# Products of zeros at launch, and a list of its own for ScalarE in the last eight slots of a four-layer sequence kernel

## The chip, the cores and the metric

The kernel runs on one core of a Trainium2 chip. The metric is the device time of one execution in microseconds (us); lower is better. Engines are called by the profile's names: PE is TensorE (PEld its weight loads), DVE is VectorE, ACT is ScalarE, POOL is GpSimd, SP is SyncE, which here issues all DMAs.

## What is computed

Four layers with residuals over a batch of 64 sequences of 64 steps and width 256, all in float32:

```python
x = x + rnn(x, h0=cond)          # h = tanh(h @ Wh + x_t @ Wx + b), 64 steps one after the other
x = x + attention(x, ax=cond)    # 16 heads; each step looks at itself, its two neighbours and one relay
x = x + lstm(x, h0=cond)         # a = x_t @ Wx + b + h @ Wh; i, f, o = sigmoid(...), g = tanh(...)
                                 # c = f * c + i * g; h = o * tanh(c)
x = x + rnn(x, h0=cond)          # second tanh layer
```

## The kernel before

The program is a pipeline over 80 **slots**. In slot s the first RNN makes its step s, the keys of step s-2 are projected, scores come at s-4, the mix of values at s-6, the output projection from slot 10 on, the LSTM's input projection ("gate inputs", `GATE_X`) of number v = s-12, the LSTM step t = s-14, and the second RNN its step s-16. Each engine has one list of instructions, written out in Python in the order in which it takes them; semaphores join the lists. Nothing is reordered at run time.

The last slots have little in them. From slot 72 on the attention is done. What is left is the end of the gate inputs (v = 60 to 63, slots 72 to 75), of the LSTM (t = 58 to 63, slots 72 to 77) and of the second RNN (to slot 79).

In such a slot PE runs, in order: the RNN's hidden product (`rnn_step`, L816), the LSTM's hidden product (`lstm_step`, L838, four f32 products into `ps_lstm`), the transpose of the RNN's result (L827), the gate inputs (`project_gates`, six products into `ps_k`, L859 to L861), the transpose of the LSTM's new h (`turn_lstm`, L845), and the input products of the next slot's RNN (L809). ACT runs: the RNN's tanh (L385), the seed of `ps_rnn` (L397), in even v the split of x (L416), the LSTM's gates (L454), the copy of the RNN's h (L445), tanh of the cell (L458), then `keep_gate_x` (L434), `seed_gates` (L411), `keep_h2` (L463) and `seed_gate_x` (L425). DVE computes the cell between L454 and L458 and the new h behind it (L624 to L635).

The gate inputs are projected for two steps at once, half of the gate columns at a time. `ps_k` then holds two steps in its partitions 0 to 63 and 64 to 127, and `keep_gate_x` copies each to its own place of `gate_x`. Even v gives the first half of both steps (the lower partitions of `gate_x`), odd v the second half. `seed_gates(t)` copies a complete step into `ps_lstm`, onto which `lstm_step(t)` then accumulates. `keep_h2` brings the transposed h out of PSUM to `h2`, the other operand of `lstm_step`. So the next LSTM step waits for both `seed_gates` and `keep_h2`.

At launch SP issues the loads one after the other (identity, biases, x, RNN weights, h0, the condition, then 1 MB weight blocks). PE waits for `ld_first` (identity, RNN weights, h0, condition) and begins with a product that marks the bank `ps_rnn` as begun (`prime`, L793). DVE's three memsets (`rows`, `score`, `cell`) end in the semaphore `zeroed`. The weights come in f32 and are split by ACT and DVE in slots 0 to 4 (L494 and L606), each when its load has landed. All loads have fixed places in SP's list.

Of the kernel before, what the change touches and what calls it, by code (L numbers as in the profile page):

```python
# [5 lines left out]
N, T, D = 64, 64, 256  # L6
HEADS, HEAD_DIM = 16, 64
E = HEADS * HEAD_DIM
P = 128
# [21 lines left out]
GATE_X = 12  # L31
LSTM = 14
RNN3 = 16
SLOTS = T + RNN3

def sequence_stack_kernel(nc, x_in, cond_in, cond2_in, gate_bias_in, rnn_bias_in, rnn_half_bias_in, q_bias_in, k_bias_in, v_bias_in, out_bias_in,
                          identity_in, rnn0_in, rnn3_in, lstm_x_in, lstm_h_in, wq_in, wk_in, wv_in, wo_in, out):
    f32, f32r = mybir.dt.float32, mybir.dt.float32r  # L40
    ALU, ACT, AX = mybir.AluOpType, mybir.ActivationFunctionType, mybir.AxisListType

    ctx = ExitStack()
    with ctx:
        def sb(name, shape, dt=f32):
            return ctx.enter_context(nc.sbuf_tensor(name, [P, *shape], dt))

        def bank(name):
            return ctx.enter_context(nc.psum_tensor(name, [P, 512], f32))

        def sem(name):
            return ctx.enter_context(nc.semaphore(name))
# [45 lines left out]
        rows = sb("rows", [D])  # L98
# [5 lines left out]
        gate_x = sb("gate_x", [3, G])  # L104
# [19 lines left out]
        def wo_by_k(a):  # L124
            return a[:].rearrange("p (k f) c -> p k (f c)", k=KT)

        ps_q, ps_k, ps_lstm, ps_rnn = bank("ps_q"), bank("ps_k"), bank("ps_lstm"), bank("ps_rnn")
        ps_hid, ps_att, ps_o, ps_w = bank("ps_hid"), bank("ps_att"), bank("ps_o"), bank("ps_w")
# [9 lines left out]
        primed, zeroed = sem("primed"), sem("zeroed")  # L138
        rnn_seeded, q_seeded, gate_seeded = sem("rnn_seeded"), sem("q_seeded"), sem("gate_seeded")
# [5 lines left out]
        x2_hi_done, x2_lo_done, gate_x_seeded, gate_x_mm, gate_x_kept = (  # L145
            sem(n) for n in ("x2_hi_done", "x2_lo_done", "gate_x_seeded", "gate_x_mm", "gate_x_kept"))
# [17 lines left out]
        lstm_mm, gates_done, forgot, gained, cell_done, tanh_c, new_h_done, turned, h2_done = (  # L164
            sem(n) for n in ("lstm_mm", "gates_done", "forgot", "gained", "cell_done", "tanh_c", "new_h_done",
                             "turned", "h2_done"))
        stored = [sem("stored0"), sem("stored1")]

        def wait(eng, semaphore, value):
            if value > 0:  # L170
                eng.wait_ge(semaphore, value)

        def step_of(slot, offset):
            t = slot - offset
            return t if 0 <= t < T else None
# [5 lines left out]
        def pair_columns(i):  # L181
            return columns(2 * i, 2)

        def pair_ended(slot):

            i, s = divmod(slot, 2)
            return i if s == 1 and i < PAIRS else None
# [19 lines left out]
        def width(slot):  # L207
            return D if alone(slot) is None else P
# [16 lines left out]
        def _(sp):  # L225
# [56 lines left out]
            sp.dma_start(hid[:, (RNN3 + 1) % 2, :, N:2 * N], cond_in).then_inc(ld_rnn3, 16)  # L282
            for slot in range(SLOTS + 2):
                u = step_of(slot, KEYS)
# [28 lines left out]
        def _(pool):  # L313
# [46 lines left out]

            for slot in range(SLOTS):
                i = pair_ended(slot)
# [16 lines left out]
        def _(act):  # L379
            def rnn_tanh_step(slot):  # L380
                if slot == 0:
                    act.wait_ge(zeroed, 1)
                act.wait_ge(rnn_mm, slot + 1)
                w = width(slot)
                nc.scalar.activation(rows[:, 0:w], ps_rnn[:, 0:w], ACT.Tanh).then_inc(rnn_tanh, 1)  # L385

            def seed_rnn(slot):

                if slot == 0:
                    act.wait_ge(primed, 1)  # L390
                    act.wait_ge(ld_half_bias, 16)
                if slot == RNN3:
                    act.wait_ge(ld_bias, 16)
                wait(act, rnn_tanh, slot)
                l = alone(slot)
                b = rnn_bias[:] if l is None else rnn_half_bias[:, l]
                nc.scalar.activation(ps_rnn[:, 0:width(slot)], b, ACT.Copy).then_inc(rnn_seeded, 1)  # L397

            def seed_queries(u):
                if u == 0:  # L400
                    act.wait_ge(primed, 2)
                    act.wait_ge(ld_q_bias, 16)
                wait(act, prod_done, u)
                nc.scalar.activation(ps_q[:], q_bias[:, u % 2], ACT.Copy).then_inc(q_seeded, 1)  # L404

            def seed_gates(t):
# [3 lines left out]
                wait(act, gates_done, t)  # L410
                nc.scalar.activation(ps_lstm[:], gate_x[:, t % 3], ACT.Copy).then_inc(gate_seeded, 1)  # L411

            def split_x2(i):
                act.wait_ge(x2_done, i // 2 + 1)
                wait(act, gate_x_mm, 2 * i)
                nc.scalar.activation(x2_hi[:], X[:, :, pair_columns(i)], ACT.Copy).then_inc(x2_hi_done, 1)  # L416
# [102 lines left out]
            def double_wh():  # L519
# [3 lines left out]
                    last = nc.scalar.activation(g, g, ACT.Copy, scale=2.0)  # L523
                last.then_inc(wh_doubled, 1)

            def double_gate_bias():
                act.wait_ge(ld_gate_bias, 16)
                g = gate_bias[:, :, 2 * P:3 * P]
                nc.scalar.activation(g, g, ACT.Copy, scale=2.0).then_inc(gate_bias_doubled, 1)

            seed_rnn(0)
            for slot in range(SLOTS):
                rnn_tanh_step(slot)
                if slot + 1 < SLOTS:
                    seed_rnn(slot + 1)
                v = step_of(slot, GATE_X)
                pair_begins = v is not None and v % 2 == 0
                if pair_begins and slot >= T:
                    split_x2(v // 2)
                u = step_of(slot, SCORES)  # L540
                if u is not None:
                    seed_queries(u)
                u = step_of(slot, MIX)
                if u is not None and u % 2 == 0:
                    exponentials(u // 2)
                t = step_of(slot, LSTM)
                if t is not None:
                    lstm_gates(t)
                if pair_begins and slot < T:
                    split_x2(v // 2)  # L550
                keep_hidden(slot)
                if slot == 0:
                    for k in range(KT):
                        split_w(wk_hi[:, k], stage_k[:, k], ld_wk, wk_hi_done)
                if slot == 2:
                    for k in range(KT):
                        split_w(wq_hi[:, k], stage_q[:, k], ld_wq, wq_hi_done)
                if slot == 3:
                    split_w(wo_by_k(wo_hi)[:, 0], stage_o[0], ld_wo, wo_hi_done, KT)
                if slot == 4:  # L560
                    split_w(wo_by_k(wo_hi)[:, 1], stage_o[1], ld_wo, wo_hi_done, KT)
                if slot == 4:
                    split_wx(0)
                if t is not None:
                    lstm_tanh_c(t)
                u = step_of(slot, KEYS)
                if u is not None:
                    keep_keys(u)
                v = step_of(slot, GATE_X)
                if v is not None and u is not None:  # L570
                    seed_gate_x(v)
                i = pair_ended(slot)
                if i is not None:
                    split_xd(i)
                u = step_of(slot, TURN)
                if u is not None:
                    split_att(u)
                if v is not None:
                    keep_gate_x(v)
                v = step_of(slot, LSTM - 1)  # L580
                if v is not None:
                    seed_gates(v)
                if t is not None:
                    keep_h2(t)
                v = step_of(slot + 1, GATE_X)
                if v is not None and step_of(slot + 1, KEYS) is None:
                    seed_gate_x(v)
                i = pair_ended(slot)
                if i is not None:
                    split_q(i)  # L590
                if slot == 4:
                    split_wx(1)
                    keep_relay_turned()
                if slot == 5:
                    keep_relay_rows()
                if slot == 6:
                    keep_relay_out()
                if slot == 10:
                    double_wh()
                    double_gate_bias()  # L600

        @block.vector
        def _(dve):
# [132 lines left out]
            nc.vector.memset(cell[:], 0.0).then_inc(zeroed, 1)  # L736
            for slot in range(SLOTS):
                v = step_of(slot, GATE_X)
# [51 lines left out]
        def _(pe):  # L790
# [138 lines left out]
            def project_out(c, h):  # L929
# [12 lines left out]
                                     start=(f == 0 and m == 0), stop=(f == F - 1))  # L942
                last.then_inc(o_mm, 1)

            pe.wait_ge(ld_first, 64)
            prime(ps_rnn[:, 0:D], identity[:], rnn_w[0][:, 0, 0])
            rnn_inputs(0)
            for slot in range(SLOTS):
                rnn_step(slot)
                t = step_of(slot, LSTM)  # L950
# [28 lines left out]
                v = step_of(slot, GATE_X)  # L979
# [62 lines left out]
```

## Time and profile before

| | |
|---|---|
| median of 3 runs | 744.02 us (743.98 to 744.42) |
| the profiled execution: its time | 744.87 us |
| its span (first to last instruction) | 743.1 us |
| TensorE's granted clock, mean | 0.987 |
| busy share PE, PEld, DVE, ACT, POOL | 93%, 63%, 79%, 60%, 57% |

Times in the trace are counted from the start of the span, in us. A granted clock of 1.00 is 2.4 GHz, 0.50 is 1.2 GHz. In the timeline a row is a run of equal instructions: start, time to the end of the last, engine, line, operation, what it writes and reads, and how many; in brackets how long the engine sat idle before it and what ended that. Two instructions may overlap by their latency, so start to start is often the better measure than the duration.

### The profile page before, as it was taken

The numbers are of one execution on the slowest core, as the hardware profiler recorded it, in microseconds if no ns is written. First come the engines' busy times: TensorE is split into PE (matmuls) and PEld (weight loads), VectorE is DVE, ScalarE is ACT, GpSimd is POOL, SyncE is SP. The second block draws the span as 40 slices with busy tenths as digits, with TensorE's granted clock in tenths as the row PEclk, the third lists the DMA queues.
The fourth block names the chain that finished last, engine by engine and source line by source line (L and its number), as shares of the span: only waits on it lengthen the run. The fifth ranks groups of instructions, "written<-read, shape, count | busy, mean of one in ns | idle before, by whom it ended". The sixth has DMA issues, their size and how long they took to land.

```text
span 743.1 us, 12936 instructions
## 1 busy us (share of the span) xinstructions
PE 688.1 (93%) x4217; PEld 471.5 (63%) x4217; DVE 587.9 (79%) x966; ACT 446.5 (60%) x1026; POOL 420.1 (57%) x452
## 2 busy tenths in 40 slices
PE   5867989999999999999999999999999999897985
PEld 2555757676666767676766767676766667564543
DVE  2679998988889897988888897988888897886221
ACT  3634365756666675757666665757566665655562
POOL 1138766755666565666566565765566675556001
PEclk9999999999999999999999999999999999999996
DMA  8932111111111121211111120212111111200000
GB/s 289 304 98 68 29 36 23 29 30 40 35 42 44 22 57 22 57 30 50 30 37 44 36 51 16 57 30 57 23 36 44 43 29 22 51 15 2 14 15 15
DMA packets 22114, 36.62 MB, mean 49 GB/s; under 512 B 3616, under 2 KB 11424, under 8 KB 21408
## 3 DMA queue, kind: packets, MB, share of 16 engines
q1 hardware_dynamic: 22048, 35.80, 18.0%
q8 instruction: 35, 0.57, 0.3%
q14 instruction: 31, 0.25, 0.1%
HBM read 13.76 MB, written 4.19 MB: 24 GB/s over the span
## 4 chain that ended last, share of the span: by engine, by line
PE 69%; DVE 11%; ACT 9%; issue 7%; DMA 3%; POOL 1%; SPq 0%; DVEq 0%; ACTq 0%; POOLq 0%
PE ps_lstm L838 14%; PE ps_k L859 7%; PE ps_k L861 6%; PE ps_k L860 6%; PE ps_rnn L809 4%; PE ps_rnn L816 4%; PE ps_o L859 4%; PE ps_o L860 4%; PE ps_o L861 4%; PE ps_att L901 3%; ACT gate_x L434 3%; PE ps_q L860 3%; PE ps_q L859 3%; PE ps_q L861 3%; DVE weighing L696 3%
## 5 line engine op out<-in xcount | busy, mean ns | idle before, releaser
L335 POOL TENSOR_TENSOR att<-relay_weight,relay_d 128x512 f32<-128x512 f32 x64 | 68.2, 1066 | 117.1 <-DVE relay_weight L663 109.9
L838 PE MATMUL ps_lstm<-lstm_wh,h 128*64 128x512 f32 x512 | 123.4, 603 | 10.0 <-ACT h L463 7.9
L696 DVE TENSOR_TENSOR weighing<-ps_q,key 128x1536 f32<-128x1536 f32 (+1 forms) x84 | 113.4, 1370 | 6.6 <-issue 2.8
L340 POOL TENSOR_TENSOR weighing<-weighing 128x512 f32<-128x512 f32 x64 | 86.0, 1343 | 56.2 <-DVE weighing L675 56.1
L675 DVE TENSOR_TENSOR weighing<-ps_w,key 128x1536 f32<-128x1536 f32 (+1 forms) x84 | 113.4, 1369 | 1.1
L703 DVE TENSOR_REDUCE score<-weighing 128x24 f32<-128x1536 f32 x64 | 112.2, 1753 | 2.2
L434 ACT ACTIVATE gate_x<-ps_k 64x512 f32<-64x512 f32 x128 | 75.9, 593 | 53.0 <-PE ps_k L861 52.1
L345 POOL TENSOR_TENSOR att<-weighing 128x512 f32<-128x512 f32 x64 | 82.1, 1282 | 9.5 <-POOL weighing L342 0.4
L342 POOL TENSOR_TENSOR weighing<-weighing,att 128x512 f32<-128x512 f32 x64 | 82.2, 1284 | 0.0
L385 ACT ACTIVATE rows<-ps_rnn 128x256 f32<-128x256 f32 (+1 forms) x80 | 27.2, 340 | 88.8 <-PE ps_rnn L816 88.6
L809 PE MATMUL ps_rnn<-rnn_w,X 128*64 128x256 f32 (+1 forms) x640 | 76.0, 361 | 0.4 <-ACT ps_rnn L397 0.4
L624 DVE SCALAR_TENSOR_TENSOR gates<-gates,cell 128x128 f32<-128x128 f32 x64 | 20.3, 318 | 68.4 <-ACT gates L454 68.4
L838 PEld LDWEIGHTS ps_lstm<-lstm_wh,h 128*64 128x64 f32 x512 | 34.1, 138 | 63.7 <-issue 38.4
L859 PE MATMUL ps_o<-att_hi,wo_hi 128*128 128x256 f32 x256 | 74.2, 290 | 0.0
L816 PE MATMUL ps_rnn<-rnn_w,hid 128*64 128x256 f32 (+1 forms) x640 | 71.7, 347 | 0.0
L319 POOL TENSOR_TENSOR xd<-X,cond 128x256 f32<-128x256 f32 x32 | 24.9, 778 | 82.7 <-DVE X L641 82.7
L860 PE MATMUL ps_o<-att_lo,wo_hi 128*128 128x256 f32 x256 | 71.5, 279 | 0.0
L861 PE MATMUL ps_o<-att_hi,wo_lo 128*128 128x256 f32 x256 | 71.3, 279 | 0.0
L859 PE MATMUL ps_k<-wx_hi,x_hi 128*128 128x512 f32 x128 | 56.4, 440 | 4.9 <-ACT ps_k L425 2.9
L359 POOL TENSOR_TENSOR X<-X,hid 128x128 f32<-128x128 f32 x64 | 31.7, 496 | 50.8 <-ACT hid L445 50.8
L859 PE MATMUL ps_q<-wq_hi,q_hi 128*128 128x512 f32 x128 | 51.4, 401 | 7.5 <-ACT ps_q L404 7.5
L859 PE MATMUL ps_k<-wk_hi,xd_hi 128*128 128x512 f32 x128 | 55.5, 434 | 0.0
(103 smaller groups left out, 1612.7 us busy)
## 6 DMA issues: line engine op xcount, KB each, us to landing
key<-key SPq DMA_DIRECT2D x128, 128.0 KB, 2.2
out<-X SPq DMA_DIRECT2D x16, 256.0 KB, 2.5
X<-x_in SPq DMA_DIRECT2D x10, 256.0 KB, 3.1
rnn_w<-rnn_in SPq DMA_DIRECT2D x2, 512.0 KB, 4.1
key<-wk_in SPq DMA_DIRECT2D x1, 1024.0 KB, 7.6
weighing<-wq_in SPq DMA_DIRECT2D x1, 1024.0 KB, 10.6
lstm_wh<-wv_in SPq DMA_DIRECT2D x1, 1024.0 KB, 12.2
X<-x_in SPq DMA_DIRECT2D x1, 1024.0 KB, 13.4
```

What stands on the lines that cost most here:

```text
L340: nc.gpsimd.tensor_tensor(mix[:, 0], mix[:, 0], mix[:, 1], ALU.add).then_inc(mix_pair, 1)
L342: nc.gpsimd.tensor_tensor(mix[:, 2], mix[:, 2], att[:, u % 2], ALU.add).then_inc(mix_pair2, 1)
L434: last = nc.scalar.activation(gate_x[g * N:(g + 1) * N, (2 * i + s) % 3], ps_k[s * N:(s + 1) * N], ACT.Copy)
L675: last = nc.vector.tensor_tensor(by_head(mix[:, j:j + n]), w.unsqueeze(2).broadcast_to([P, n * HH, HEAD_DIM]), by_head(key[:, h, a:a + n]) ...
L696: last = nc.vector.tensor_tensor(prod[:, j:j + n], ps_q[:].unsqueeze(1).broadcast_to([P, n, HALF]), key[:, h, a:a + n], ALU.mult)
L703: nc.vector.tensor_reduce(score[:, u % 2, 0:J].rearrange("p j h -> p (j h)"), by_head(prod[:]), AX.X, ALU.add).then_inc(summed, 1)
L809: nc.tensor.matmul(ps_rnn[r, cols], X[:, k, columns(t)], rnn_w[layer][:, 0, k, w], start=False, stop=False, skip_group_check=True)
L816: last = nc.tensor.matmul(ps_rnn[r, cols], hid[:, (slot + 1) % 2, k, layer * N:(layer + 1) * N], rnn_w[layer][:, 1, k, w], start=False, st ...
L838: last = nc.tensor.matmul(ps_lstm[half * N:(half + 1) * N], h2[:, k], lstm_wh[:, k, half], start=False, stop=(k == KT - 1), skip_group_che ...
L859: nc.tensor.matmul(dst, s_hi, m_hi, start=start, stop=False, skip_group_check=True)
L860: nc.tensor.matmul(dst, s_hi, m_lo, start=False, stop=False, skip_group_check=True)
L861: return nc.tensor.matmul(dst, s_lo, m_hi, start=False, stop=stop, skip_group_check=True)
```

## The change

Two parts. First, PE gets ten f32 products of the zeroed tile `rows` (128x128 against 128x256) ahead of its wait for the first loads; they write into `ps_o`, which the kernel first uses in slot 5, and they wait for `zeroed`. Second, for slots 72 to 79 ACT takes its instructions from a function of its own, `last_slot`. There `seed_gates` and `keep_h2` stand ahead of the copies of the gate inputs; in slots with an odd v the seed is written in two halves, the lower from `gate_x` and the upper straight from `ps_k`, and then only the copy for the other step is left. No instruction of DVE, POOL or SP is changed.

```diff
+LAST = T + 8
+WARM = 10
...
+            def seed_gates_first_half(t):
+                act.wait_ge(gate_x_kept, 2 * (t // 2) + 1)
+                wait(act, gates_done, t)
+                nc.scalar.activation(ps_lstm[0:N], gate_x[0:N, t % 3], ACT.Copy)
+
+            def seed_gates_second_half(t):
+                act.wait_ge(gate_x_mm, t + 2)
+                nc.scalar.activation(ps_lstm[N:2 * N], ps_k[0:N], ACT.Copy).then_inc(gate_seeded, 1)
+
+            def keep_second_half(t):
+                wait(act, gate_seeded, t)
+                nc.scalar.activation(gate_x[N:2 * N, t % 3], ps_k[N:2 * N], ACT.Copy).then_inc(gate_x_kept, 1)
...
+            def last_slot(slot):
+                v, t, w = step_of(slot, GATE_X), step_of(slot, LSTM), step_of(slot, LSTM - 1)
+                second = v is not None and v % 2 == 1
+                rnn_tanh_step(slot)
+                if slot + 1 < SLOTS:
+                    seed_rnn(slot + 1)
+                if v is not None and not second:
+                    split_x2(v // 2)
+                if t is not None:
+                    lstm_gates(t)
+                keep_hidden(slot)
+                if t is not None:
+                    lstm_tanh_c(t)
+                if second:
+                    seed_gates_first_half(w)
+                    seed_gates_second_half(w)
+                elif w is not None:
+                    seed_gates(w)
+                if t is not None:
+                    keep_h2(t)
+                if second:
+                    keep_second_half(v)
+                elif v is not None:
+                    keep_gate_x(v)
+                v = step_of(slot + 1, GATE_X)
+                if v is not None:
+                    seed_gate_x(v)
...
             for slot in range(SLOTS):
+                if slot >= LAST:
+                    last_slot(slot)
+                    continue
...
+            pe.wait_ge(zeroed, 1)
+            for _ in range(WARM):
+                nc.tensor.matmul(ps_o[:, 0:D], rows[:, 0:P], rows[:], start=True, stop=True, skip_group_check=True)
             pe.wait_ge(ld_first, 64)
             prime(ps_rnn[:, 0:D], identity[:], rnn_w[0][:, 0, 0])
```

Line numbers of the changed kernel are its own. ACT's list in slot 72 (v even), from the copy of the RNN's h to the next slot's tanh, before:

```order
L445 ACTIVATE hid<-ps_hid 128x2x64
L458 ACTIVATE gates<-cell 128x128
L434 ACTIVATE gate_x<-ps_k 64x512 x2
L411 ACTIVATE ps_lstm<-gate_x 128x512
L463 ACTIVATE h<-ps_hid 128x128
L425 ACTIVATE ps_k<-gate_bias 128x512
L385 ACTIVATE rows<-ps_rnn 128x128
```

and with the change:

```order
L464 ACTIVATE hid<-ps_hid 128x2x64
L477 ACTIVATE gates<-cell 128x128
L415 ACTIVATE ps_lstm<-gate_x 128x512
L482 ACTIVATE h<-ps_hid 128x128
L453 ACTIVATE gate_x<-ps_k 64x512 x2
L444 ACTIVATE ps_k<-gate_bias 128x512
L389 ACTIVATE rows<-ps_rnn 128x128
```

The two copies out of `ps_k` moved from ahead of the seed and of h to behind both. ACT's list in slot 73 (v odd), the same stretch, before:

```order
L445 ACTIVATE hid<-ps_hid 128x2x64
L458 ACTIVATE gates<-cell 128x128
L434 ACTIVATE gate_x<-ps_k 64x512 x2
L411 ACTIVATE ps_lstm<-gate_x 128x512
L463 ACTIVATE h<-ps_hid 128x128
L425 ACTIVATE ps_k<-gate_bias 128x512
```

and with the change:

```order
L464 ACTIVATE hid<-ps_hid 128x2x64
L477 ACTIVATE gates<-cell 128x128
L420 ACTIVATE ps_lstm<-gate_x 64x512
L425 ACTIVATE ps_lstm<-ps_k 64x512
L482 ACTIVATE h<-ps_hid 128x128
L430 ACTIVATE gate_x<-ps_k 64x512
L444 ACTIVATE ps_k<-gate_bias 128x512
```

Three instructions stood ahead of h, and two stand there now. PE's list at launch with the change (before, it begins at the second of these rows, as L793):

```order
L997 MATMUL ps_o<-rows 128x256 x10
L843 MATMUL ps_rnn<-rnn_w,identity 128x256
L859 MATMUL ps_rnn<-rnn_w,X 64x128 x4
L866 MATMUL ps_rnn<-rnn_w,hid 64x128 x4
L877 MATMUL ps_hid<-identity,rows 128x128
```

Only the ten products are new; the rest of PE's list is the same to the end. (The trace shows an f32 product as two PE instructions.)

## Rows read from the trace of the kernel before

**Rows 1.** The page, busy time and granted clock over the span.
```profile
PE 688.1 (93%) x4217; PEld 471.5 (63%) x4217; DVE 587.9 (79%) x966; ACT 446.5 (60%) x1026; POOL 420.1 (57%) x452
PEclk9999999999999999999999999999999999999996
```

**Rows 2.** Windows (stretch, length, busy of PE, PEld, DVE, ACT, POOL, clock, DMA).
```profile
400.00:500.00 100.00, 98.98 (x600) 69.39 (x600) 86.05 (x137) 63.15 (x141) 63.49 (x67) 1.00 0.16 38
700.00:710.00 10.00, 8.00 (x58) 4.65 (x56) 2.59 (x9) 7.01 (x18) 1.20 (x2) 1.00 0.01 2
```

**Rows 3.** Chain that ended last, launch (start, share of it, what).
```profile
3.61 4.02 DMA cond<-cond_in
...
7.67 1.23 PE ps_rnn L793 x2
...
15.11 3.61 PE ps_att L852 x8
...
19.58 0.83 PE ps_rnn L816 x8
...
33.05 2.78 DMA key<-key
```

**Rows 4.** Line L852, all its matmuls (ns min/median/max, first and last start).
```profile
L852 PE MATMUL ps_att<-key,cond x8: 1061/1061/1117, 15.0 to 17.7; 128*64 128x512 f32 x8
...
L852 PE MATMUL ps_w<-lstm_wh,cond x8: 592/592/643, 26.0 to 27.4; 128*64 128x512 f32 x8
```

**Rows 5.** Windows, one of the launch and two of the end.
```profile
19.00:20.00 1.00, 1.00 (x12) 1.00 (x10) 0.00 (x0) 0.00 (x0) 0.03 (x1) 1.00 1.05 430
```
```profile
726.50:727.00 0.50, 0.50 (x7) 0.42 (x8) 0.00 (x0) 0.28 (x1) 0.00 (x0) 0.76 0.00 0
...
730.00:730.50 0.50, 0.50 (x6) 0.16 (x2) 0.00 (x0) 0.00 (x0) 0.00 (x0) 0.82 0.00 0
```

**Rows 6.** Timeline of ACT, 26 to 29 us.
```profile
26.18 1.06 ACT L494 ACTIVATE wo_hi<-gate_x 128x1024 fp32r<-128x1024 f32 x1 [1.18 <-DMA rnn_w<-wo_in]
...
27.93 0.40 ACT L478 ACTIVATE q_hi<-X 128x256 fp32r<-128x256 f32 x1
28.89 0.28 ACT L385 ACTIVATE rows<-ps_rnn 128x128 f32<-128x128 f32 x1 [0.56 <-PE ps_rnn L816]
```

**Rows 7.** Timeline, slot 72's LSTM step, where h is early.
```profile
697.70 0.61 PE L816 MATMUL ps_rnn<-rnn_w,hid 128*64 128x128 f32 x8
698.14 1.89 PE L838 MATMUL ps_lstm<-lstm_wh,h 128*64 128x512 f32 x8
...
700.07 0.60 ACT L454 ACTIVATE gates<-ps_lstm 128x512 f32<-128x512 f32 x1 [0.79 <-PE ps_lstm L838]
```

**Rows 8.** Timeline, end of slot 72 (v = 60) and slot 73's LSTM step.
```profile
701.91 1.18 ACT L434 ACTIVATE gate_x<-ps_k 64x512 f32<-64x512 f32 x2
...
702.38 0.33 PE L845 MATMUL ps_hid<-identity,gates 128*128 128x128 f32 x1 [0.69 <-DVE gates L635]
...
703.13 0.61 PE L816 MATMUL ps_rnn<-rnn_w,hid 128*64 128x128 f32 x8
703.60 0.28 ACT L463 ACTIVATE h<-ps_hid 128x128 f32<-128x128 f32 x1
...
703.93 1.94 PE L838 MATMUL ps_lstm<-lstm_wh,h 128*64 128x512 f32 x8 [0.19 <-ACT h L463]
...
705.92 0.60 ACT L454 ACTIVATE gates<-ps_lstm 128x512 f32<-128x512 f32 x1 [1.04 <-PE ps_lstm L838]
```

**Rows 9.** Timeline, end of slot 73 (v = 61) and slot 74's LSTM step.
```profile
707.88 1.19 ACT L434 ACTIVATE gate_x<-ps_k 64x512 f32<-64x512 f32 x2
...
708.23 0.33 PE L845 MATMUL ps_hid<-identity,gates 128*128 128x128 f32 x1 [0.69 <-DVE gates L635]
...
709.73 0.28 ACT L463 ACTIVATE h<-ps_hid 128x128 f32<-128x128 f32 x1
...
710.06 1.94 PE L838 MATMUL ps_lstm<-lstm_wh,h 128*64 128x512 f32 x8 [0.47 <-ACT h L463]
...
710.94 0.40 ACT L416 ACTIVATE x_hi<-X 128x256 fp32r<-128x256 f32 x1
...
712.04 0.60 ACT L454 ACTIVATE gates<-ps_lstm 128x512 f32<-128x512 f32 x1 [0.71 <-PE ps_lstm L838]
```

**Rows 10.** Timeline, end of slot 76 and slot 77's LSTM step.
```profile
726.33 0.33 PE L845 MATMUL ps_hid<-identity,gates 128*128 128x128 f32 x1 [2.09 <-DVE gates L635]
...
728.21 2.87 PE L838 MATMUL ps_lstm<-lstm_wh,h 128*64 128x512 f32 x8
```

## The prediction, on record before the changed kernel ran

> **What bounds the kernel now.** I read the busy line first [rows 1]: PE is busy 93% of the span. The windows say where it is not. In the middle a stretch of 100 us has 98.98 us of PE work and nothing else near it [rows 2]; the change touches no instruction there. At the two ends PE waits: in 700 to 710 it is busy for 8.00 us of 10 and ACT for 7.01 [rows 2]. So I read the chain and the timelines of the ends.
>
> At launch the chain goes over SP's issues and the load of the condition, which lands at 7.63 (3.61 + 4.02), and then runs mostly on PE until 28.89 [rows 3, 6]. Here the clock matters. L852 runs twice with the same shape: at 15 us each instruction takes 1061 ns, at 26 us it takes 592 [rows 4]. First to last, its eight start within 2.7 us there and within 1.4 here [rows 4]. So PE ran at the low level, 1.2 GHz, up to about 20.4, although the granted clock of that stretch reads 1.00 [rows 5]; before it rose PE had worked without a pause worth the name from 15.0 on. I go by the durations. If the column were right, the ten products could give nothing and would only stand in the way. In a sentence of its own: the Trainium skill (TensorE: Matmul & The Clock Gate, "What's actually happening") has the half rate as the state before any work, so by it the durations are right and the column isn't; by the column the launch term below would be a loss of up to 2.4 us, by the page and the durations a gain.
>
> At the end the next LSTM step (L838) is what every slot waits for. In slots 73 and 74 PE sat idle for 0.19 and 0.47 us until ACT had copied h [rows 8, 9]; ACT came late because two copies of 0.59 us and a seed stood ahead of h, while the transpose of h had been issued at 702.38 and 708.23.
>
> **Part one, the products.** They start when `zeroed` comes, at about 1.5, in time in which PE does nothing (its first instruction is at 7.67 [rows 3]). No row shows this shape in a row. The nearest is L793, the same 128x256 in f32 at the low level: 1.23 us for one product of two instructions [rows 3], with the latency of the last in it. L852 has eight instructions with twice the columns in 3.61 us, two of them side by side on half the array each, so 0.45 us for an instruction of half the columns alone. Ten products are 20 instructions: 9.0 us at the low level by L852 (12.3 by L793 as the upper bound), 4.5 at the high one. Wholly low they end at about 10.5, wholly high at 6.0; I take a rise in the middle, an end near 8.3, so the first true product comes 0.6 late. It and the two groups behind it (L793, and then L809 and L816, about 2 us in the chain) then run in half their time, which gives that back within slot 0. The large piece is L852, 3.61 us, with the group behind it (L809 and L816, ending at 20.41): at the high level they end 2 to 3 us sooner.
>
> But that is not carried on. ACT at 26.18 waits for the load of wo, 1.18 us, and SP's order and the bytes ahead of that load don't change [rows 6]. From there ACT runs its list without a gap to 27.93 + 0.40 = 28.33 and then waits 0.56 us for PE's RNN product before the tanh at 28.89 [rows 6]. PE will be 2 us or more earlier there, so this wait goes, and no more: **0.56 us**. Behind it the chain is ACT up to the copy of the keys and their move at 33.05 [rows 3]; all of this is relative to the tanh, so the 0.56 holds. Bounds: 0 (if the move of the keys, 2.78 us, meets loads that end when they did) and 0.56 as the most, since the wo load stands in the way. If the products were wholly low they would push the first true product by up to 10.5 - 7.67 = 2.8 us and by their being low gain nothing; I count 2.4 in the rival.
>
> **Part two, the list of the last slots.** It changes four slots, 72 to 75; from 76 on the order is what it was. Three costs decide: when h is out, when the seed is in, and PE's own list. From the transpose L845 to L838 PE has L809 and L816 to do: 703.13 - 702.38 = 0.75 to L816 [rows 8], and from L816 to L838 0.44 where h is early [rows 7]. So L838 can start no sooner than 1.19 us behind L845.
>
> Even v (slots 72 and 74). The seed takes the place of L434 at 701.91 and ends near 702.5; h follows once the transpose is out, 702.38 + 0.33, so at about 702.75 to 703.0. L838 is then bound by PE: 702.38 + 1.19 = 703.57 against 703.93 [rows 8], 0.36. Where PE isn't waiting for h, the gates follow L838's start by 700.07 - 698.14 = 1.93 [rows 7], against 705.92 - 703.93 = 1.99 [rows 8]: 0.06 more. **0.42 each.**
>
> Odd v (slots 73 and 75). The two half seeds take as long as the two copies did, 1.19 (a half has 64 partitions and the same 512 columns), from 707.88 to 709.07 or a little sooner, since the first half waits for nothing of PE; h follows at 709.1, L838 at h + 0.33 (709.73 to 710.06) = 709.43. PE alone would allow 708.23 + 1.19 = 709.42 [rows 9]. Both say 709.4 against 710.06: **0.63**, and 0.05 at the gates if PE is the bound. I take 0.65.
>
> What is queued behind: the copies and the seed of `ps_k` for the next gate inputs now come after h, and the RNN's tanh of the next slot after them. In even slots they are 1.2 + 0.6 us behind h at about 702.75, so the tanh is at about 704.6 and the seed of `ps_rnn` at 704.9; PE needs the tanh only behind L838 (703.57 + 1.8 = 705.4), and ACT must be free for the gates at 705.5. Both hold, with 0.4 us and more to spare. In odd slots h moves ahead but one copy moves behind it, so ACT's later work stands where it was: the split of x at 710.94 to 711.34 [rows 9], while the gates are wanted at 709.43 + 1.95 = 711.4. That just fits. The gate inputs of v = 62 then wait for the split's second half on DVE, some 0.5 us, but they have 0.7 us to spare: that is how long PE waited before L845 [rows 8]. So I cost all of it at nothing; if the split came 0.2 late, the odd slot would lose 0.2.
>
> Sum of part two: 2 x 0.42 + 2 x 0.65 = **2.1 us** (1.7 to 2.2). With part one 2.7 us. The profiled execution has 744.87 with a span of 743.1, so its span should be 740.4; it stands 0.85 above the median. From the median: 744.0 - 2.7 = **741.3 us**.
>
> **One thing moves without being touched: the low clock at the end.** The granted clock fell in 726.5 to 727 and rose in 730 to 730.5 [rows 5], after PE had sat idle for 2.09 us ahead of L845 [rows 10]. It cost slot 77 1.88 - 1.19 = 0.69 us between L845 and L838 and 2.87 - 1.94 = 0.93 us in L838 [rows 8, 10]: 1.6 us. All this comes 2.7 us sooner now, and the fall may spare slot 77 or strike another.
>
> **Rivals.** (1) *The launch gives nothing*: the products push the start by what they give back, or the key moves end when the loads let them. For it speaks that DMA was at its full share in 19 to 20 [rows 5]; against it that PE's wait at 28.89 is plain. 744.0 - 2.1 = 741.9. (2) *The low stretch at the end falls elsewhere*: 741.3 - 1.6 = 739.7 if slot 77 is spared, 741.3 + 1.6 = 742.9 if one more stretch of the kind comes. (3) *The products don't do what they say*: zeros don't bring the clock up, they run wholly low, and PE starts 2.4 us late and is the chain to 28.89: 744.0 + 2.4 - 2.1 = 744.3. (4) *The last list pays little*: the split of x and the tanh hold the gates up; only the even slots and the launch pay, 744.0 - 0.8 - 0.6 = 742.6 or a little more. (5) *Slower*: as in (3), but the rise of the clock, which came at 20.4, moves behind 28.9. From 20.4 to 28.9 PE is most of the chain; if the whole 8.5 us took twice as long, up to 8.5 + 2.4, about 11 us, would be lost. It decides the sign from a launch loss of 3.6 us (2.1 of part two and 1.5 of measurement); at half its price the time is 744.0 + 5.5 - 2.1, about 747. Against it: PE has more to do ahead of 20 us than before, not less.
>
> **How the numbers follow.** The forecast 0.55 (740.7 to 742.1 by its bounds), (1) 0.15, (2) 0.10 for 739.7 and 0.07 for 742.9, (3) 0.05, (4) 0.05, (5) 0.03. What a measurement can tell from no change is about 0.2%, 1.5 us, so faster means below 742.5: 0.55 + 0.15 + 0.10 = 0.80. The 742.9, 744.3 and half of what is near 742.6 are "same", 0.16 with rounding; slower 0.04. A range from 739.6 to 743.0 leaves out (3) and (5) and a little more, about 0.1 to 0.15.
>
> **What would show it.** The products begin near 1.5 and their later instructions take half the time of the first; L793 starts at 8 to 8.6; L852 at 15 us takes 592 ns; ACT's wait for wo stays at 26.2 and grows to 3 us or more; the tanh of slot 4 stands at 28.3 and the keys' move at 32.5. In the last slots L838 follows L845 by 1.2 us in slots 73 to 76 without a wait for h, and these slots together are 2.1 us shorter. Wrong would be: L852 still at 1061 ns, a wait of DVE or PE for the split in slot 74, or a granted clock of 0.5 ahead of 720.

## The result, and the profile after

| | before | changed |
|---|---|---|
| median, lowest and highest of 6 runs | 744.13 us (743.17 to 745.22) | 739.11 us (737.03 to 740.49) |
| ratio | | 0.9927 (0.9909 to 0.9945) |
| profiled execution: time, span, mean clock | 744.87, 743.1, 0.987 | 737.03, 735.2, 0.997 |

The changed kernel is 5.0 us faster, 0.7%; 2.7 us were forecast, and 739.11 lies 0.5 us below the range. The kernel before repeats within 2 us here and the changed one within 3.5. The profiled execution of the changed kernel happens to be its fastest. That spread is the key to the rest.

The page of the changed kernel, busy time and granted clock over the span:

```profile
PE 684.6 (93%) x4237; PEld 470.0 (64%) x4237; DVE 588.5 (80%) x966; ACT 446.0 (61%) x1026; POOL 419.6 (57%) x452
...
PEclk9999999999999999999999999999999999999999
```

Against [rows 1] PE is busy 3.5 us less although it has 20 more instructions, and the last slice of the clock no longer reads 6: at the end of this execution the clock is low only from 734 us on, for its last 1.2 us.

**The launch.** Timeline of the changed kernel, PE, and then ACT (line numbers are its own: L997 the products, L843 `prime`, L902 the condition's projection, L513 the copy of wo, L389 the tanh; L492 brings the keys out and the move follows):

```profile
1.40 7.38 PE L997 MATMUL ps_o<-rows 128*128 128x256 f32 x20 [1.40 <-DVE cell L786]
8.62 0.59 PE L843 MATMUL ps_rnn<-rnn_w,identity 128*128 128x256 f32 x2
...
14.39 3.38 PE L902 MATMUL ps_att<-key,cond 128*64 128x512 f32 x8
```
```profile
26.62 1.06 ACT L513 ACTIVATE wo_hi<-gate_x 128x1024 fp32r<-128x1024 f32 x1 [3.37 <-DMA rnn_w<-wo_in]
...
28.67 0.27 ACT L389 ACTIVATE rows<-ps_rnn 128x128 f32<-128x128 f32 x1
```

The products end at 8.78, `prime` takes 0.59 in place of 1.23 [rows 3]. The step of the working that this bears out is the middle rise: the instructions of L997 take 634 ns up to a start at 6.3 (the first 796) and 379 from about 7.1 on. L902 took 3.38 all the same, and its instructions still took 1061 ns in the median, the sign that the prediction had named for being wrong. The clock had fallen again at about 13.9, after PE had waited 1.38 us, and stayed low until 17.3. The windows show it, which they could not for the start before [rows 5] (columns as there):

```profile
14.00:15.00 1.00, 1.00 (x3) 0.46 (x5) 0.27 (x2) 0.53 (x2) 0.00 (x0) 0.50 1.03 434
```

It did not reach the tanh of slot 4, because ACT then waited 3.37 us for wo, against 1.18 before [rows 6]. That tanh has no wait for PE left and follows the start of the wo copy by 2.05 us, where it was 2.71. But wo itself landed 0.44 later, so the tanh is only 0.22 earlier. Even that was gone for a moment: the keys' move behind it took 3.21 us against 2.78 [rows 3] and ended 0.2 later than before. By the tanh of slot 9 the changed kernel was 0.42 ahead and by that of slot 15 0.73.

**The last slots.** Timeline of the changed kernel, slots 72 and 73 (L415 the seed, L420 and L425 its halves, L482 h, L895 the transpose, L888 the LSTM's product, L473 the gates, L435 the split of x):

```profile
699.98 0.58 ACT L415 ACTIVATE ps_lstm<-gate_x 128x512 f32<-128x512 f32 x1
...
700.46 0.33 PE L895 MATMUL ps_hid<-identity,gates 128*128 128x128 f32 x1 [0.69 <-DVE gates L685]
700.82 0.28 ACT L482 ACTIVATE h<-ps_hid 128x128 f32<-128x128 f32 x1 [0.26 <-PE ps_hid L895]
...
701.64 1.89 PE L888 MATMUL ps_lstm<-lstm_wh,h 128*64 128x512 f32 x8
...
703.57 0.60 ACT L473 ACTIVATE gates<-ps_lstm 128x512 f32<-128x512 f32 x1
...
705.42 0.58 ACT L420 ACTIVATE ps_lstm<-gate_x 64x512 f32<-64x512 f32 x1
705.89 0.33 PE L895 MATMUL ps_hid<-identity,gates 128*128 128x128 f32 x1 [0.71 <-DVE gates L685]
706.01 0.57 ACT L425 ACTIVATE ps_lstm<-ps_k 64x512 f32<-64x512 f32 x1
706.50 0.26 ACT L482 ACTIVATE h<-ps_hid 128x128 f32<-128x128 f32 x1
...
707.07 1.89 PE L888 MATMUL ps_lstm<-lstm_wh,h 128*64 128x512 f32 x8
708.62 0.40 ACT L435 ACTIVATE x_hi<-X 128x256 fp32r<-128x256 f32 x1
709.01 0.60 ACT L473 ACTIVATE gates<-ps_lstm 128x512 f32<-128x512 f32 x1
```

L888 follows L895 by 1.18 us in both, against 1.55 and 1.83 before [rows 8, 9], and PE doesn't wait for h. The split of x ends at 709.02 and the gates start at 709.01: it just fitted. PE did wait 0.32 us for the split's second half on DVE in slot 74, a sign that the prediction had named for being wrong. It cost nothing: from gates to gates that slot took as long as the next. From gates to gates the slots now take 5.43 and 5.44 us; before they took 5.85 and 6.12.

**Where the 7.9 us of the two profiled executions are.** I set the starts of the LSTM's gates (L454, L473) of the same step against each other:

```
gates of slot     before   changed   ahead by   gained since the row above
  65              636.40    635.46     0.94     0.94  launch, and what grew to here
  72              700.07    698.14     1.93     0.99  low stretch at 675 to 679 in before only
  76              724.02    719.87     4.15     2.22  ACT's own list, four slots
  77              731.12    725.29     5.83     1.68  low stretch at 726.5 in before only
  end of span     743.1     735.2      7.9      2.07  low from 733.5 on in before, from 734 on in changed
```

The list gave 2.22 where 2.1 were forecast. 4.7 of the 7.9 us lie where the clock was low in the trace before and high in the changed kernel's. Two windows of the kernel before, of the stretches at 675 and at the end:

```profile
675.00:679.00 4.00, 3.51 (x11) 2.75 (x11) 3.35 (x4) 0.91 (x2) 3.15 (x5) 0.57 0.00 0
...
733.50:734.00 0.50, 0.50 (x4) 0.34 (x6) 0.00 (x0) 0.17 (x1) 0.00 (x0) 0.59 0.00 0
```

Not every low stretch costs time. The trace before has one more, from 54 to 58, which the changed kernel's lacks; the changed kernel was 0.41 us ahead at the tanh of slot 7, in front of it, and 0.42 at that of slot 9, behind it. The fall after slot 76 is the one of [rows 5] and [rows 10]; in the changed kernel the two stretches around its slot 77 read (columns as in [rows 2])

```profile
725.00:727.00 2.00, 0.50 (x3) 0.14 (x1) 0.85 (x3) 0.86 (x3) 0.59 (x1) 1.00 0.00 0
727.00:729.00 2.00, 1.35 (x17) 0.99 (x17) 0.58 (x2) 0.50 (x3) 0.00 (x0) 1.00 0.00 0
```

although PE sat idle there as long as it had in the kernel before. Ahead of its transposes in slots 76 and 77 it waited the same 2.09 us [rows 10]:

```profile
722.17 0.33 PE L895 MATMUL ps_hid<-identity,gates 128*128 128x128 f32 x1 [2.09 <-DVE gates L685]
...
727.59 0.33 PE L895 MATMUL ps_hid<-identity,gates 128*128 128x128 f32 x1 [2.09 <-DVE gates L685]
```

### The profile page after: what moved, and what is told of

Read it like the earlier page. It is cut to its first block, busy times and chain, and to the rows that moved or that the text cites. A ratio compares the mean times of both kernels' runs of the same rounds, so it can differ in the third digit from the quotient of the medians.

```text
span 735.2 us, 12974 instructions
## 1 busy us (share of the span) xinstructions
PE 684.6 (93%) x4237; PEld 470.0 (64%) x4237; DVE 588.5 (80%) x966; ACT 446.0 (61%) x1026; POOL 419.6 (57%) x452
## 4 chain that ended last, share of the span: by engine, by line
PE 68%; DVE 9%; ACT 9%; issue 7%; DMA 4%; POOL 2%; SPq 1%; DVEq 0%; ACTq 0%; POOLq 0%
PE ps_lstm L888 14%; PE ps_k L909 7%; PE ps_k L911 7%; PE ps_k L910 6%; PE ps_rnn L859 4%; PE ps_o L909 4%; PE ps_o L910 4%; PE ps_o L911 4%; PE ps_rnn L866 3%; PE ps_q L910 3%; PE ps_q L909 3%; PE ps_q L911 3%; PE ps_att L951 3%; PE ps_hid L877 3%; ACT gate_x L453 2%
## 5 line engine op out<-in xcount | busy, mean ns | idle before, releaser
L888 PE MATMUL ps_lstm<-lstm_wh,h 128*64 128x512 f32 x512 | 122.2, 598 | 8.6 <-ACT h L482 6.6
L453 ACT ACTIVATE gate_x<-ps_k 64x512 f32<-64x512 f32 x124 | 73.5, 592 | 51.7 <-PE ps_k L911 50.8
L389 ACT ACTIVATE rows<-ps_rnn 128x256 f32<-128x256 f32 (+1 forms) x80 | 27.1, 339 | 83.2 <-PE ps_rnn L866 82.9
L859 PE MATMUL ps_rnn<-rnn_w,X 128*64 128x256 f32 (+1 forms) x640 | 72.9, 349 | 0.4 <-ACT ps_rnn L401 0.4
L888 PEld LDWEIGHTS ps_lstm<-lstm_wh,h 128*64 128x64 f32 x512 | 33.9, 136 | 60.7 <-issue 37.7
L866 PE MATMUL ps_rnn<-rnn_w,hid 128*64 128x256 f32 (+1 forms) x640 | 69.1, 336 | 0.0
L877 PEld LDWEIGHTS ps_hid<-identity,rows 128*128 128x128 f32 x128 | 14.1, 140 | 66.5 <-issue 50.2
```

What stands on the lines that cost most here:

```text
L453: last = nc.scalar.activation(gate_x[g * N:(g + 1) * N, (2 * i + s) % 3], ps_k[s * N:(s + 1) * N], ACT.Copy)
L859: nc.tensor.matmul(ps_rnn[r, cols], X[:, k, columns(t)], rnn_w[layer][:, 0, k, w], start=False, stop=False, skip_group_check=True)
L866: last = nc.tensor.matmul(ps_rnn[r, cols], hid[:, (slot + 1) % 2, k, layer * N:(layer + 1) * N], rnn_w[layer][:, 1, k, w], start=False, st ...
L888: last = nc.tensor.matmul(ps_lstm[half * N:(half + 1) * N], h2[:, k], lstm_wh[:, k, half], start=False, stop=(k == KT - 1), skip_group_che ...
```

## Experiments

Twelve kernels were run in three jobs of four, each job on another chip and with the kernel before beside it. For each execution the time and the mean granted clock were kept.

### The parts alone, and both kernels again

The kernel before and the changed one once more, without an edit. Expected:

> The kernel before, unchanged, run for the granted clock and span of each of its executions. Theory A (low stretches of TensorE's clock cost time, and they come more often or longer in the kernel before): its executions differ by up to 2 us or more and the slow ones have the lower mean clock; at a mean clock of 0.987 some 744.9 us, at 0.995 some 741 us. Theory B (the clock matters little and the two edits save 5 us by their own work): its times stay within 1 us of 744.1 whatever the clock.

> The changed kernel again, for its executions beside those of the other three on the same chip: about 739.1 us, mean clock 0.985 to 0.997, with the lower clock in the longer executions. Theory A: the sum of the two parts alone, 0.7 + 2.2 us, is less than the 5 us seen, and the rest goes with the mean clock.

The products alone, and the list alone:

```diff
-LAST = T + 8
+LAST = SLOTS          # products_only: last_slot is never called
```
```diff
-            for _ in range(WARM):
-                nc.tensor.matmul(ps_o[:, 0:D], rows[:, 0:P], rows[:], ...)      # list_only
```

> Only the ten products at launch; ACT's old list to the end. By its own work the launch saves 0.4 to 0.9 us (the shift read from the two traces at 90 and at 640 us). Theory A: about 743.5 us, with the same spread over the clock as the kernel before. Theory C (the products also set when the clock's later falls come): 741 to 742 us, and a higher mean clock than before.

> Only ACT's own list for the last eight slots; no products at launch. By its own work it saves 2.2 us (slots 72 to 75 in the two traces). Theory A, if the denser slots spare themselves low stretches: 740 to 741 us and a higher mean clock than before; if not, 741.9 us.

Measured, with the ratio to the kernel before on the same chip:

| | median us | lowest to highest | executions | ratio (95%) | mean clock |
|---|---|---|---|---|---|
| before_again | 743.51 | 741.71 to 744.91 | 12 | 1.0009 (0.9996 to 1.0022) | 0.9886 |
| products_only | 742.84 | 739.28 to 744.04 | 12 | 0.9986 (0.9970 to 1.0002) | 0.9898 |
| list_only | 740.37 | 738.84 to 741.65 | 7 | 0.9959 (0.9944 to 0.9975) | 0.9913 |
| both_again | 739.29 | 737.72 to 739.65 | 6 | 0.9944 (0.9927 to 0.9962) | 0.9920 |

The kernel before had 24 more executions there, median 743.18, 740.42 to 744.48. Theory B falls: of its 36 executions the ten with a mean clock of 0.987 took 742.7 to 744.9 (median 744.2), the three at 0.995 took 740.4 to 740.7. The same kernel moves by 3.6 us with its clock. The changed kernel's twelve go the same way: 740.5 at 0.985, 738.9 to 739.4 at 0.990, 737.0 and 737.5 at 0.997. A line for each kernel with one common slope over these 67 executions (six of the first measurement among them) puts the list 2.3 us, the products 1.0 and both 3.3 us under the kernel before at one clock; 0.001 of mean clock is 0.38 us. The mean clock itself rises from 0.9893 to 0.9918, another 0.9 us. That the two add up to the 4.2 of this chip (0.9944) is how the line was drawn and proves nothing. The 0.9 rests on twelve executions of the changed kernel, whose clock runs from 0.985 to 0.997, and is good to some 0.8 us by that scatter. The 5.0 of the first measurement came of it that its six runs of the kernel before were drawn high (743.2 to 745.2, against a median of 743.4 over these 36). That they were draws at a low mean clock I infer, since their clock was not kept.

Against what was expected: theory A's 744.9 and 741 us at a clock of 0.987 and 0.995 came out as 744.2 and 740.6, and list_only and both_again came out as theory A had it. products_only lies between theory A (743.5) and theory C (741 to 742) and tells neither from the other, nor from no change.

### Fillers for the idle times: is it the clock?

```diff
+            def keep_clock(slot):
+                if slot == 69:
+                    pe.wait_ge(x2_done, CHUNKS - 1)
+                if slot == T + LSTM - 2:
+                    pe.wait_ge(x2_done, CHUNKS)
+                if slot in (69, T + LSTM - 2, T + LSTM - 1):
+                    for _ in range(8 if slot == 69 else 7):
+                        nc.tensor.matmul(ps_o[:], wk_hi[:, 0, 0:P], wk_hi[:, 0, 0:G], start=True, stop=True, ...)
...
+                keep_clock(slot)          # ahead of turn_att
```

> The kernel before with filler products for TensorE where it sits idle for some 2 us late in the program: 8 in slot 69 ahead of the transpose of att, 7 each in slots 76 and 77 ahead of the LSTM's transpose (f32r 128x512, 0.23 us each at the high level; they write into ps_o, which nobody reads then). Theory A (low stretches after these idle times cost up to 1.0 us at 675 and 3.7 us at the end): mean clock above 0.993, median 740 to 741 us instead of 743.4, and a spread under 1.5 us. Theory B (the clock's fall costs little, ACT and DVE set the end): within 0.5 us of 743.4, or slower by what the fillers push.

> The changed kernel with the same fillers. Theory A: with the low stretches gone from both, the difference to the filled kernel before is the edits' own work, 2.7 to 3.3 us (fitted over 67 executions at one clock: 3.3), not 4.2: about 737 us. If the difference stays at 4.2 or more, the low clock isn't where the rest of the gain came from.

> ACT's own list and the fillers, no products: with the clock held high at the end this is the list's own work alone. Theory A: 2.2 us under the filled kernel before (739.5), 737.2 us, and the products' share is what is left to 736.5, some 0.7 us. Theory D (list and products need each other): 738.5 us or more.

> The products and the fillers, ACT's old list. Theory A: 0.6 to 1.0 us under the filled kernel before, some 738.7 us. Theory E (the launch gives nothing, the move of the keys eats it): 739.5 us.

| with fillers | median us | lowest to highest | ratio to before (95%) | mean clock |
|---|---|---|---|---|
| neither edit (before_fill) | 739.53 | 738.32 to 740.03 | 0.9948 (0.9930 to 0.9966) | 0.9960 |
| products (products_fill) | 739.23 | 738.27 to 740.64 | 0.9949 (0.9934 to 0.9965) | 0.9967 |
| list (list_fill) | 737.71 | 736.84 to 738.43 | 0.9931 (0.9917 to 0.9945) | 0.9965 |
| both (both_fill) | 736.52 | 736.03 to 737.44 | 0.9911 (0.9891 to 0.9930) | 0.9966 |

22 products of no use make the kernel before 3.8 us faster (theory A had 2.4 to 3.4), and its spread shrinks from 4.8 us (740.25 to 745.01, 23 executions in that job) to 1.7 (six executions; under 1.5 was expected). With the clock held up in both, the two edits are worth 739.53 - 736.52 = 3.0 us, as theory A has it, and not 4.2.

The parts are less sure. The middle two rows are of another job than the outer two, with the kernel before at 742.54 there and at 743.31 here. By the medians the list is worth 1.8 us without the products and 2.7 with them, the products 0.3 and 1.2; by the ratios to the kernel before, which take the job out, it is 1.3 and 2.8, and 0.0 and 1.5. So neither list_fill (737.2 expected) nor products_fill (738.7 or 739.5) decides between its theories. If the two edits simply add, the difference of the jobs drops out of the averages: 2.25 us for the list and 0.75 for the products. With five or six executions a kernel each of these is good to some 0.7 us, so the products' share is not told from nothing by the times alone.

The traces split the end more sharply. From the LSTM's gates of slot 72 to those of 76, from 76 to 77, and from there to the end of the span, in us:

```
                               72 to 76         76 to 77        77 to end
no list, no fillers (4)     23.93 to 23.95    7.10 to 7.12    11.2 to 12.0
list, no fillers:
  changed kernel                21.73             5.42             9.9
  both_again, list_only     21.72, 21.71          5.42        11.2, 11.3
  both_order                    21.73             7.10            12.0
fillers, no list (2)        23.94, 23.95          5.43            10.0
fillers and list (4)        21.72, 21.73      5.43, 5.44       9.9, 10.0
```

The four slots take 2.2 us less in every trace with the list than in any without it. A fall of the clock at slot 77 costs 1.68, low stretches behind it 1.2 to 2.1, and the fillers take both away. With up to 1.0 for the one at 675, which four of the eight traces without fillers have and none with, this makes up the 3.8. Timeline of both_fill, slot 76 and 77 (L905 the fillers):

```profile
718.90 1.86 PE L905 MATMUL ps_o<-wk_hi 128*128 128x512 f32 x7
721.25 0.33 PE L895 MATMUL ps_hid<-identity,gates 128*128 128x128 f32 x1 [0.49 <-DVE gates L685]
...
722.43 1.89 PE L888 MATMUL ps_lstm<-lstm_wh,h 128*64 128x512 f32 x8
```

The fillers end 0.49 us ahead of the transpose and so cost nothing, and L888 stays at 1.89. both_fill is the fastest kernel of the study, 2.8 us under the changed one by the medians of two jobs and 2.5 by their ratios.

### The launch: what caps it

The order of SP's loads, on the kernel before and on the changed one:

```diff
-            load_x(2)                                   # ahead of the loads of wo
...
+            load_x(2)
             sp.dma_start(gate_bias[:], gate_bias_in).then_inc(ld_gate_bias, 16)
```

> The kernel before with SP's list changed: the 1 MB load of x's steps 8 to 23 stands behind the LSTM's x weights instead of ahead of wo. The wo load then lands some 2.4 us sooner. Theory L1 (the launch is capped by the wo load, and without the products PE is the bound right behind it, a slack of 0.56 us): 0 to 0.6 us faster than before. Theory L2 (the whole launch hangs on loads): 1.5 us or more faster.

> The changed kernel with the same order of loads. L1: ACT's wait for wo, 3.37 us in the changed kernel, shrinks to about 1, and the products pay what the load had taken away: 1.5 to 2.4 us faster than the changed kernel, about 737 us. L2: no more than what the order gave the kernel before.

Measured: before_order 742.84 us, 0.9995 (0.9980 to 1.0010), no change; both_order 739.80 us, 0.9954 (0.9937 to 0.9971), no better than the changed kernel. The first fits L1 and leaves L2 only the edge of its interval. For the second L1 had 1.5 to 2.4 us, and they did not come. The ACT timeline of both_order, and PE some 15 us later:

```profile
22.86 1.06 ACT L513 ACTIVATE wo_hi<-gate_x 128x1024 fp32r<-128x1024 f32 x1 [0.99 <-DMA rnn_w<-wo_in]
...
25.75 0.28 ACT L389 ACTIVATE rows<-ps_rnn 128x128 f32<-128x128 f32 x1 [0.74 <-PE ps_rnn L866]
```
```profile
40.80 1.98 PE L970 MATMUL ps_o<-gate_x,att 128*64 128x128 f32 x16
```
```profile
40.00:43.00 3.00, 3.00 (x25) 2.35 (x25) 2.01 (x2) 0.83 (x2) 0.73 (x1) 0.50 0.27 62
```

The wait for wo shrank to 0.99 as expected and the tanh came 2.9 us sooner. Then the keys' move, issued at 29.91, took 5.21 us in the chain (3.21 in the changed kernel). It was issued 2.9 us earlier, while the last of the loads ahead of it were still under way (the one issued at 16.37 landed 15.7 us later). PE sat idle for 4.26 us, its clock fell (low from 36.5 to 43.5), and L970 took 1.98 us against 1.09 in the changed kernel. So in this trace the loads cap the launch at a second place behind wo. Most of the gain was lost there, but not all: at the tanh of slot 15 both_order is 1.6 us ahead of the kernel before, the changed kernel 0.7 and both_again 1.1. That the median shows none of it may be the clock, whose mean was 0.9884 over the twelve executions of both_order against 0.9918 in the changed kernel; no run tells.

The number of products, on both_fill (`WARM = 4` and `WARM = 18`):

> Both edits and the fillers, but four products in place of ten. They end near 5 us, all at the low level, and TensorE waits for the loads again. Theory A (the products pay by bringing the clock up ahead of 20 us): the launch gain is lost, as with no products, 737.2 us. If it stays at 736.5, the gain of the launch isn't the clock's.

> Both edits and the fillers, 18 products. The eight more take 0.43 us each at the high level, so the first true product comes 3.4 us later, at 12 us. In the changed kernel TensorE had ended its RNN product 1.6 us before ACT asked for it at 28.67. Theory A: that slack takes 1.6 us, the rest is lost: 736.5 + 1.8 = 738.3 us. If the wait for wo (3.37 us) took all of it, 736.5; if nothing took it, 739.9.

Measured: 18 products 738.47 us (737.95 to 739.29), close to the 738.3 worked out, though in part by luck: L843 starts at 11.44, 2.8 us later than in the changed kernel and not 3.4, since in this trace the products' instructions take 379 ns from 5.8 on already, and the base is of another job. Four products 737.00 us (736.47 to 738.05), between the two answers: not told apart. The traces tell more. From the start of the wo copy to the tanh of slot 4:

```
                     wo copy   tanh   apart
no products
  before              26.18   28.89   2.71
  before_again        25.78   28.55   2.77
  list_only           25.52   29.50   3.98
  before_fill         24.40   28.38   3.98
  list_fill           24.46   28.44   3.98
ten products
  changed kernel      26.62   28.67   2.05
  both_again          25.57   27.62   2.05
  products_only       25.87   27.92   2.05
  both_fill           24.68   26.73   2.05
  products_fill       27.07   29.12   2.05
four: fill_warm4      24.82   28.69   3.87
18:   fill_warm18     25.08   28.54   3.46
```

With ten products the tanh comes 2.05 us behind wo in each of five traces, which is ACT's own list. Without them it waits for PE in each of five, at 28.4 to 29.5, whenever wo comes. In list_only, wo had landed before ACT came to it, and the wait for PE is 1.46 us:

```profile
29.50 0.28 ACT L389 ACTIVATE rows<-ps_rnn 128x128 f32<-128x128 f32 x1 [1.46 <-PE ps_rnn L866]
```

and so it is with 18, where PE is late for another reason:

```profile
28.54 0.28 ACT L389 ACTIVATE rows<-ps_rnn 128x128 f32<-128x128 f32 x1 [1.31 <-PE ps_rnn L866]
```

The mean of the five is 28.75 without and 28.01 with, 0.74 us, and at the tanh of slot 15 the difference of the same ten traces is still 0.76. It agrees with the 0.75 of the averages above, but to 0.01 by luck: the five times scatter by 1.1 us without the products and by 2.4 with them. In the eight of these traces in which ACT waited for wo it landed between 24.7 and 27.1, with the same list of loads. With the products that is the scatter of the launch. Four products leave PE as late as none (3.87 apart, and L843 still takes 1.22 us). Yet their median is 0.7 us under list_fill of the same job, which has no products. Six executions each don't settle whether that is more than scatter, so what four products gain, if anything, stays open, and with it whether the launch's gain is all the clock's.

## Why the prediction was wrong, step by step

**The list: right.** For a start of L838 1.19 us behind the transpose 1.18 came out, and for 0.42 and 0.65 us a slot 0.42, 0.68, 0.43 and 0.69, in sum 2.22 for 2.1. The cover that was named held too: the split of x was finished as the gates were wanted.

**The launch: mechanism right, mis-sized.** The products rise to the high level in the middle, true work begins under 1 us late, and the 0.56 us wait at 28.89 goes and no more: so it was. But the gain for L852 did not come as worked out: the clock had fallen again by then and it ran at the low level as before, with a granted clock of 0.50 long ahead of 720, so two signs of being wrong stood in the trace. And 0.56 was read from one execution in which wo landed late, at 26.2. The tanh without products is held by PE, with products by wo, so the term is the difference of two times of which one varies by 2.4 us: 0.74 on average, good to some 0.9. To take 0.56 as the most, since the wo load stands in the way, was wrong: the 1 to 2 us by which PE was early did count whenever wo was early.

**The low clock at the end: the step that failed.** The working named it, priced it (1.6 us in slot 77) and then counted it at nothing in the forecast, as if it were as likely to strike the changed kernel as the one before. The mean clock rose from 0.9893 to 0.9918 instead, 0.9 us at the fitted slope. Slot 77 was spared in three of the four traces with the list and no fillers, which is the first half of rival (2): its 739.7 had a chance of 0.10 and was the nearest of all the numbers to the 739.1 measured. Its price of 1.6 us was right, 1.68. Two costs were not priced at all: the low stretch at 675 (0.99 us in the traces) and the two last slots at the low level (2.07). The range ended at one spared slot, and the measurement lay under it.

**The base: 0.6 us more.** Of the three runs shown and the three more of the first measurement five lay above 743.4, the median of the 36 executions of the next job, which reach down to 740.4. A spread of 0.4 us in three runs looked like a sharp base and was luck.

Of the 2.2 us between 741.3 and 739.1 the base is thus 0.6, the mis-sized work 0.3 to 0.6 (3.0 to 3.3 for 2.7), and the clock 0.9.

Why the changed kernel meets fewer falls is shown only in part. In the traces without the list and without fillers (four: before, before_again, products_only, before_order) the clock fell between 724.5 and 727, ahead of slot 77's LSTM product or as it began, each time. With the list, three of four (changed, both_again, list_only) had their first fall at the end only at 729 or later, behind slot 77's LSTM product, and one (both_order) at 722.5. PE's idle time ahead of the transpose is the same 2.09 or 2.10 us in all eight, so that idle time alone doesn't decide. The slots ahead are denser, but that this is the cause was argued, not tried, and four traces a side are few.

## What to carry to other kernels

Before pricing an edit of a microsecond or two, ask how much of the end and of the launch runs at the low clock, and whether three runs have sampled that. If an engine idles for 2 us while the end of the program is a chain over it, a few products of no use ahead of the wait can be worth more than a reordered list: here 3.8 us against 2.2. A term that is the gap between a load's landing and a computed time should be priced over several executions, not from the one trace.

## What the runs showed of the hardware

Products of zeros raised PE's clock: 20 instructions of 128x256 took 7.38 us from 1.40 on, the slowest 796 ns and the fastest 379, and what followed ran at the high level until 13.9. Four such products left the clock low: the next product took 1.22 us, as with none, against 0.59 behind ten. In the eight traces without fillers PE sat idle for 2.09 or 2.10 us ahead of the transpose before slot 77's LSTM product; the clock fell behind that in five and not in three. The granted clock reads 1.00 at the start of a trace until the first change, although the instructions there take twice their time: L852's 1061 ns against 592 [rows 4].
